# One reduce over two neighbouring PSUM banks for a head's row maxima, with the ring of banks moved to 3 to 6

### Which function is being tuned?

```python
def _attn(x, ctx, wq, wk, wv, wo, bo, heads):      # heads = 20, dh = 16
    ...
    sim = jnp.einsum('bhid,bhjd->bhij', q, k) * scale
    a = jax.nn.softmax(sim, axis=-1)
    out = jnp.einsum('bhij,bhjd->bhid', a, v)
    ...
h1 = _ln(x, n1_g, n1_b)                              # x: (8, 512, 320)
x = _attn(h1, h1, q1, k1, v1, o1_w, o1_b, heads) + x
h2 = _ln(x, n2_g, n2_b)
x = _attn(h2, context, q2, k2, v2, o2_w, o2_b, heads) + x   # context: (8, 512, 192)
h3 = _ln(x, n3_g, n3_b)
proj = h3 @ ff_w1 + ff_b1
a, g = jnp.split(proj, 2, axis=-1)
ff = a * jax.nn.gelu(g, approximate=False) @ ff_w2 + ff_b2
return ff + x
```

### Which lines change?

VectorE's `smax` looks up the banks of the head's two halves. Where the second is the first plus one, it does nothing for the first half, and at the second half it waits until both matmuls are done and reduces both banks with one instruction, which counts two on the semaphore that frees banks. Where they are not neighbours it does as before. Bank 7 leaves the ring and bank 6 enters, so that the ring's banks are 3, 4, 5 and 6; the outputs' accumulator goes from bank 6 to bank 7, and the other users of banks 6 and 7 swap with them.

```diff
-ST, OB, LB = 0, 6, 2
+ST, OB, LB = 0, 7, 2
 RING = 3
-TURN_BANKS = (3, 4, 5, 7)
+TURN_BANKS = (3, 4, 5, 6)
 ACC = ((0, 1), (OB, LB))
-FF_BANKS = (3, 4, 5, 7)
+FF_BANKS = (3, 4, 5, 6)
...
         n = TILES.index(t)
-        return ps[:, (0, 7, 3, 4, 5, 0, 1, 2)[n], :] if n < 8 else ps[:, turn_bank("tile", t), 0:HALF]
+        return ps[:, (0, 6, 3, 4, 5, 0, 1, 2)[n], :] if n < 8 else ps[:, turn_bank("tile", t), 0:HALF]
...
     def values_bank(a, t):
-        return ((7, OB, 0, 1), (2, OB, 0, 1))[a][t]
+        return ((6, OB, 0, 1), (2, OB, 0, 1))[a][t]
...
             G, j = i // GH, i % GH
             if j == 0 and qt == 0 and G >= 2:
                 dve.wait_ge(mt_ready, G - 1)
+            row = j % 2 * GH // 2 + j // 2
+            b = turn_bank("smax", i, 0)
+            if turn_bank("smax", i, 1) == b + 1:
+                if qt:
+                    dve.wait_ge(smax_ready, 2 * i + HT)
+                    nc.vector.tensor_reduce(nm[:, G % 2, :, row:row + 1], ps[:, b:b + HT, :], AX_X, ALU.max,
+                                            negate=True).then_inc(smax_used, HT)
+                return
             dve.wait_ge(smax_ready, 2 * i + qt + 1)
-            row = j % 2 * GH // 2 + j // 2
             nc.vector.tensor_reduce(nm[:, G % 2, qt, row:row + 1], ps[:, turn_bank("smax", i, qt), :], AX_X, ALU.max,
                                     negate=True).then_inc(smax_used, 1)
```

### Where does the old version spend its time?

The page is one execution under the profiler, slowest core; times in us unless marked ns, Lnnn a source line. Parts: engine busy times, 40 slices in busy tenths (PEclk is TensorE's granted clock), DMA queues, the critical chain, the costliest instruction groups (busy, mean ns, idle before and its releaser), DMA issues.

```text
span 274.2 us, 6575 instructions; the slowest of 8 cores (267.8 to 274.2 us)
## 1 busy us (share of the span) xinstructions
PE 241.8 (88%) x1895; PEld 175.9 (64%) x1895; DVE 172.9 (63%) x330; ACT 157.4 (57%) x304; POOL 96.3 (35%) x109
## 2 busy tenths in 40 slices
PE   0289997999989999989999988978999999899995
PEld 0267775664545675556585555544675898899994
DVE  6884458788879977978977978992000467442122
ACT  8555333888877568877578866673325456203321
POOL 7556600203030228022239763260100068443222
PEclk9999999599999999999999999995555999999999
DMA  7999905000110035210004652143200000010001
GB/s 192 283 337 305 368 14 115 3 20 24 25 45 2 22 99 165 63 76 4 22 22 146 190 165 60 58 143 70 91 0 2 0 0 2 1 50 4 0 1 50
DMA packets 12698, 22.23 MB, mean 81 GB/s; under 512 B 3656, under 2 KB 7192, under 8 KB 12664
## 3 DMA queue, kind: packets, MB, share of 16 engines
q1 hardware_dynamic: 11848, 19.57, 23.5%
q0 software_dynamic: 816, 2.23, 2.5%
HBM read 12.08 MB, written 1.74 MB: 50 GB/s over the span
## 4 chain that ended last, share of the span: by engine, by line
PE 71%; DVE 12%; issue 7%; ACT 4%; DMA 4%; DVEq 0%; POOL 0%; ACTq 0%; SPq 0%; POOLq 0%
PE ps L682 14%; PE ps L550 13%; PE ps L582 11%; PE ps L317 10%; PE ps L563 8%; DVE nm L990 7%; PE ps L740 6%; PE ps L595 3%; DMA craw<-ctx_t 2%; PE ps L603 2%; ACT pr L815 1%; PE ps L521 1%; DVE xn_start L964 1%; PE ps L499 1%; DMA sums<-onraw 1%
## 5 line engine op out<-in xcount | busy, mean ns | idle before, releaser
L990 DVE TENSOR_REDUCE nm<-ps 128x1 f32<-128x512 f32 x160 | 102.0, 682 | 20.4 <-PE ps L550 19.2
L815 ACT ACTIVATE pr<-ps 128x512 f32<-128x512 f32 x160 | 88.0, 600 | 34.2 <-PE ps L563 31.8
L563 PE MATMUL ps<-qs,ks 64*128 64x256 f32 x320 | 71.9, 332 | 0.9 <-ACT pr L815 0.9
L550 PE MATMUL ps<-ks,qs 63*128 63x512 f32 x160 | 63.9, 462 | 1.4 <-DVE nm L990 1.3
L563 PEld LDWEIGHTS ps<-qs,ks 64*128 64x128 f32 x320 | 48.2, 200 | 9.5 <-issue 8.6
L582 PE MATMUL ps<-pr,v 128*17 128x256 f32 x640 | 47.2, 419 | 0.0
L550 PEld LDWEIGHTS ps<-ks,qs 63*128 63x128 f32 x160 | 28.1, 189 | 24.2 <-issue 23.2
L682 PE MATMUL ps<-h,wah 128*128 128x256 f32 x200 | 41.2, 300 | 0.9 <-DVE wal L1069 0.9
L682 PEld LDWEIGHTS ps<-h,wah 128*128 128x128 f32 x200 | 32.5, 200 | 3.5 <-issue 3.5
L682 PE MATMUL ps<-h,wal 128*128 128x256 f32 x120 | 26.6, 291 | 0.0
L582 PEld LDWEIGHTS ps<-pr,v 128*17 128x17 f32 x640 | 15.7, 102 | 16.0 <-issue 4.9
(11 more groups left out here) (127 smaller groups left out, 347.2 us busy)
## 6 DMA issues: line engine op xcount, KB each, us to landing
war<-wa SPq DMA_DIRECT2D x6, 640.0 KB, 4.3
wbr<-wb SPq DMA_DIRECT2D x2, 800.0 KB, 4.9
outs<-onraw SPq DMA_DIRECT2D x8, 128.0 KB, 2.3
qs<-sq POOLq DMA_DIRECT2D x8, 128.0 KB, 2.4
wqk1r<-wqk SPq DMA_DIRECT2D x3, 320.0 KB, 9.1
qs<-sq SPq DMA_DIRECT2D x7, 128.0 KB, 2.4
ks<-sq_v SPq DMA_DIRECT2D x3, 256.0 KB, 5.5
ks<-sq_pr SPq DMA_DIRECT2D x3, 256.0 KB, 2.9
```

Of the source, the lines that this page charges most:

```text
L550: nc.tensor.matmul(ps[:, turn_bank("smax", i, qt), :], qs[rows_of(h, STACK), h // 2, toks], keys_of(p)[0][rows_of(h, STACK), h // 2, :], s ...
L563: ins = nc.tensor.matmul(ps[:, scores_bank(i, pair), (kt % 2) * HALF:(kt % 2) * HALF + HALF], keys_of(p)[0][rows_of(h, ROWS), h // 2, kt * ...
L815: nc.scalar.activation(pr_pairs[pair][:, i % ring, :, :].rearrange("p k n -> p (k n)"), ps[:, scores_bank(i, pair), :], ACT.Exp, scale=SCA ...
L990: nc.vector.tensor_reduce(nm[:, G % 2, qt, row:row + 1], ps[:, turn_bank("smax", i, qt), :], AX_X, ALU.max, negate=True).then_inc(smax_use ...
```

### How long did it take before?

| | |
|---|---|
| median of 3 runs | 276.86 us (275.99 to 278.44) |
| profiled execution | 275.83 us, span of its slowest core 274.2 us |
| TensorE busy | 241.8 us, 88% of the span |
| VectorE busy | 172.9 us, 63% |
| ScalarE busy | 157.4 us, 57% |
| GpSimd busy | 96.3 us, 35% |
| VectorE busy, 60 to 80 us / 120 to 140 us / 160 to 180 us | 16.68 / 17.33 / 17.97 of 20 us |
| TensorE busy, the same stretches | 18.28 / 18.81 / 17.81 of 20 us |
| chain that ended last | PE 71%, DVE 12%, issue 7%, ACT 4%, DMA 4% |

### What did the forecast say?

TensorE was taken to set the pace through the attention, with VectorE's row maxima next. Minus 1.2 us saved plus 2.3 us of longer waits gave about 1 us slower: 277.8 us, range 274.3 to 281.3.

### Did it help?

Run time went up by 1.7%.

The kernel with the change takes 280.99 us (279.21 to 282.19, 4 runs), the kernel before beside it 276.43 us (275.66 to 278.44, 4 runs): the ratio is 1.017, with a 95% interval of 1.012 to 1.022. The profiled execution took 281.58 us, with a span of 280.0 us on its slowest core (274.2 us before).

A forecast was written before the change was run, and what follows sets the result against it.

The forecast's parts named there:

- the saving: VectorE's row maxima in the attention: 3 to 4 us less work, about 1 to 1.5 us of it on the chain.
- the ring: Score matmuls refilling the ring: buffers come free later, but nearly two heads ahead of need; no loss counted.
- the clock: TensorE's granted clock in the attention: the prediction gave it no term and no size.
- The reduce itself: VectorE's paired reduce of a head's two banks: 1.2 us each, with 45 of 80 heads paired.
- The transposes of the maxima: TensorE's wait before transposing a group's maxima: 0.70 us becomes about 1.2 at five or six places, 2 to 2.5 us lost.

The follow-up runs named there:

- 30 pairs: The change with the eight heads and also the paired first heads (0, 1, 2, 3, 4 and 6) back in two instructions: 278.35 us, ratio 1.006 against the kernel before.

### Why was the prediction right on direction and range, and wrong in its steps?

**The outcome.** Forecast were 277.8 us, a range of 274.3 to 281.3, and most likely a change of under 1%, with 0.28 for slower by over 1%. Measured were 280.99 against 276.43 us, slower by 1.7% (1.2 to 2.2%). The direction and the range held, the range only at its upper end; the likeliest class did not. The idea behind the direction, that what is lost by waiting outweighs what is saved, was right; that the number lay in the range is in part luck, since the saving, the ring and the clock below were each mis-sized.

**The main cause.** The paired instruction can start only when both halves of a head's scores are there, and it frees both PSUM banks only when it ends. The first half used to be reduced while TensorE made the second. Now VectorE stands still for that time (26.4 us idle before its maxima on the slowest core instead of 20.4) and both the banks and the maxima are late. With two ordinary instructions held back in the same way, and no paired one, the kernel took 281.22 us, a ratio of 1.017, just as with the pair. With each half reduced as soon as it was there, and only the release of the first bank put off to the second, TensorE's idle time grew by 0.9 us instead of 2.7, in a single execution of 277.71 us: so it is above all the late start. With the banks moved and nothing paired it took 276.72 us, a ratio of 0.9996. TensorE, which sets the pace, waited 13.0 us for maxima instead of 9.9, and its idle time in the attention (from the first score matmul for the maxima to the last transpose of maxima, 152.8 us before and 156.8 now, medians over the cores) went from 13.3 to 16.0 us.

**The reduce itself: right.** A paired reduce was put at 1.2 us and 45 of 80 heads at paired; they were 1.221 us and 44. The Trainium skill, "VectorE: DVE Perf Modes", section "The TRN2 errata — SBUF-src ops pay a fixed extra latency per instruction", gives VectorE 120 cycles plus one per element at 0.96 GHz for PSUM sources; worked out from that, an estimate is 658 ns for one bank and 1192 ns for two, and the traces agree within 4% (682 and 1221 ns).

**The saving: right in kind, smaller than said, and not on the path.** 3 to 4 us less work on VectorE were forecast, 1.2 us of it on the chain. In the attention VectorE's busy time fell from 127.3 to 125.1 us, 2.2 us. It idled 6 us more in the same place, and the kernel that held two ordinary instructions back, and so saved nothing, was as fast as the pair: none of the saving reached the end. The count behind the 1.2 us was off too: the chain that ended last holds nine pieces of two reduces and one of three, not some 14. A pair saves 0.07 us against two reduces that are queued (1.22 instead of 1.29 us), and ends 0.54 us later after the second half's arrival when the first could have been done before it (1.22 instead of 0.68 us).

**The ring: the step that failed.** The prediction said that ring buffers come free later but nearly two heads ahead of need, so that this costs nothing. That holds at most in a ring that only scores use. The ring has four banks and a head takes two; the first half's bank is wanted by the next head but one, and where a turn, a transpose or a projection stands in the ring behind a head, one or two turns sooner, by the very next head. There the trace shows TensorE waiting 0.73 us and 0.56 us in two heads running, where it had not waited for maxima at all. The waits for the ring rose from 1.3 to 5.1 us. Eight of the 44 pairs stand before such jobs; with these eight back in two instructions the ring waits were 2.6 us and TensorE's idle time 14.0 us, so 2.0 of the 2.7 us of added idle time came from them. The ring is where the loss shows, and not its cause by itself: with the first bank freed half a microsecond sooner, but the reduces still held back, the ring waits were 1.7 us and the loss the same.

**The transposes of the maxima: a real term, wrong as a sum.** 2 to 2.5 us more waiting were forecast before them, from five or six single reduces on the chain (it holds eight of full length) less those not paired. Two of them did wait 1.24 instead of 0.70 us, but the sum fell from 8.6 to 7.9 us, because TensorE had already stood still at the ring and VectorE had caught up: with two held-back instructions and the first bank freed sooner, it rose to 11.1 us instead. With the last head of each group single, those two waits were 0.70 us again and TensorE's idle time was only 0.5 us lower.

**TensorE's clock: not in the sum.** The attention grew by 4.0 us, of which 2.7 us are idle time; the other 1.3 us are longer busy time for the same matmuls. The granted clock was at its lower level, 1.2 GHz, for 10.3 us of the attention instead of 3.8 us. Two profiles alone don't show that this is the pairing's, as the kernel with only its banks moved spent 7.2 us there. The span and the clock of every core in the runs that the ratios rest on do. Over the whole execution a core spent 23.0 us at half clock with the kernel before (mean of 19 runs), 22.6 us with only the banks moved (7 runs), 29.7 us with the change (3 runs) and 30.2 us with two ordinary instructions held back (4 runs), and the mean span of a core rose from 270.4 to 275.4 us with the change. An estimate fitted to all these runs (one slope, and one offset for each kernel) is 0.38 us of span for 1 us at half clock. By it, about half of the 5.0 us comes with the lower clock and 2.4 us would be there at an equal clock; for the two held-back instructions it is 2.5 us, and for the banks alone nothing.

The Trainium skill, "TensorE: Matmul & The Clock Gate", section "Part 1: The HAM clock gate", says that the rate is set by how busy the engine has been recently. These runs agree in so far as the kernels with the most idle time of TensorE (16.0 and 15.8 us of the attention, against 13.3 before) had the most time at half clock. Which waits make the clock fall is not shown. An episode some 95 us into the attention followed the two ring waits of 0.73 and 0.56 us on 5 of 8 cores, was on none of the 16 cores of the kernel before and of the one with only its banks moved, and was on one of 8 with the eight heads back in two instructions; but with two instructions held back it was on 5 of 8 as well, where these two waits were 0.2 us and nothing.

**What stays open.** With the eight heads single the kernel is still slower than before by about half a per cent (277.93 and 278.46 us against 276.71), and with 30 pairs by 0.6% (0.0 to 1.3%). TensorE's idle time in the attention was 0.7 and 1.3 us above the kernel before, while the time at half clock over the whole execution was not clearly longer (23.7 and 21.8 us against 23.0); which of the remaining pairs make it was not tried. Of the measured 4.6 us about 4.0 lie in the attention; the rest lies in the loading and the feed-forward part and was not traced to a cause.

### What carries over to other kernels?

Merging two instructions saves one fixed part, here 0.07 us in a backlog, and takes from the first the right to start early and to release early; by these runs it can pay only where both inputs are there when the engine comes to them, and the engine's idle time before the instruction is the sign that they are not (20.4 us here, before the change). In a ring shared by several jobs, count the distance to the next user of each buffer turn by turn, at the tightest place and from the first buffer of the merged group, and not on average. A wait that the change adds upstream can hide one that was counted downstream, so count the sum of the paced engine's waits, not each place.

### What did the runs show of the hardware?

Inside the attention TensorE's lower clock came in stretches of 3.4, 6.8 or 10.2 us. One of them began 15 to 18 us into the attention on every core traced, others on some cores only, and it was the same program on cores with 3.4 us and with 10.3 us of it. With only the banks moved, cores with 3.4 to 4.0 us at half clock were busy 138.9 to 139.6 us in the attention, and cores with 10.2 to 10.3 us were busy 142.1 to 142.5 us: about 3 us for 6.5 us at half clock. The attention of that one execution took 151.9 to 156.0 us over its cores, as far apart as the change moved the median (4.0 us). The price was not the same everywhere: with the change, seven cores with 10.2 to 10.8 us at half clock were busy only 140.7 to 141.2 us. In the change's profile one such episode shows in these stretches of core 1 (us; busy PE, PEld, DVE, ACT, POOL; granted clock, DMA share, GB/s):

```profile
120.00:125.00 5.00, 4.23 (x48) 2.26 (x48) 4.21 (x7) 3.69 (x7) 0.73 (x1) 1.00 0.36 134
125.00:130.00 5.00, 3.62 (x27) 2.56 (x24) 3.89 (x7) 3.73 (x9) 3.11 (x3) 0.96 0.02 4
130.00:135.00 5.00, 4.77 (x37) 2.52 (x37) 2.65 (x6) 2.74 (x7) 0.00 (x0) 0.70 0.01 2
```

TensorE was busy for 4.23 and 3.62 of 5 us, and then the clock fell to half for 3.4 us of the next stretches (0.04 and 0.30 of 5 us, doubled).

A reduce over two neighbouring PSUM banks took 1221 ns for 1024 elements against 682 ns for 512 in one bank, 1.05 ns per added element; no extra cost of the crossing shows. Two reduces of 512 elements in a queue took 1.29 us and four 2.48 us, so that each one behind the first added 0.60 to 0.61 us and not 0.68.
